# Second attention's z as two fp32r halves, its projection as three products, and a new order of the last stage

**Profiler page.** The page is one execution under the profiler, slowest core; times in us unless marked ns, Lnnn a source line. Parts: engine busy times, 40 slices in busy tenths (PEclk is TensorE's granted clock), DMA queues, the critical chain, the costliest instruction groups (busy, mean ns, idle before and its releaser), DMA issues.

```text
span 284.1 us, 8144 instructions
## 1 busy us (share of the span) xinstructions
PE 274.4 (97%) x3404; PEld 242.5 (85%) x3404; DVE 152.3 (54%) x315; ACT 150.2 (53%) x306; POOL 93.5 (33%) x114
## 2 busy tenths in 40 slices
PE   8899999999999999999999999999999989999992
PEld 4688999889999988999998899998898757889992
DVE  3668677411155441115554011555798999466684
ACT  3583677640267754036775403636569956753343
POOL 7514335610126621022662002412314675521112
PEclk9999999999999999999999999999999999999999
DMA  7823900350000171000024100200000000000012
GB/s 230 231 51 112 332 4 3 131 188 15 0 2 2 33 268 21 14 0 2 2 67 159 23 12 1 76 2 0 5 1 2 2 2 2 2 1 2 0 40 92
DMA packets 9459, 15.17 MB, mean 53 GB/s; under 512 B 3600, under 2 KB 6416, under 8 KB 9424
## 3 DMA queue, kind: packets, MB, share of 16 engines
q1 hardware_dynamic: 9280, 14.53, 15.9%
q10 hardware_dynamic: 144, 0.13, 0.1%
HBM read 12.82 MB, written 0.92 MB: 48 GB/s over the span
## 4 chain that ended last, share of the span: by engine, by line
PE 92%; ACT 2%; DMA 2%; DVE 1%; issue 1%; SPq 0%; POOL 0%; POOLq 0%
PE b_qk L1146 30%; PE b_vo L1146 30%; PE b_st L1220 5%; PE b_z L1237 5%; PE b_st L1146 3%; PE b_st L1204 2%; PE b_z L1459 2%; DMA xraw<-xT 2%; PE b_qk L1417 2%; PE b_z L1253 2%; PE b_st L1428 1%; PE b_vo L1446 1%; PE b_vo L1385 1%; PE b_z L1146 1%; PE b_vo L1488 1%; PE b_qk L1411 1%
## 5 line engine op out<-in xcount | busy, mean ns | idle before, releaser
L511 ACT COPY qkT<-b_qk 128x448 f32<-128x448 f32 x64 | 33.9, 532 | 57.3 <-PE b_qk L1146 55.1
L394 POOL TENSOR_TENSOR w_l<-raw,w_h 128x256 fp32r<-128x256 f32 (+1 forms) x43 | 41.2, 975 | 49.5 <-ACT w_h L497 49.5
L1146 PE MATMUL b_qk<-xt_h,w_h 128*128 128x448 f32 x120 | 44.4, 370 | 0.0
L1146 PE MATMUL b_qk<-xt_l,w_h 128*128 128x448 f32 x120 | 43.6, 363 | 0.0
L1146 PE MATMUL b_qk<-xt_h,w_l 128*128 128x448 f32 x120 | 43.5, 363 | 0.0
L387 POOL TENSOR_TENSOR probs<-probs,rinv 120x448 f32<-120x448 f32 x16 | 15.1, 942 | 60.9 <-DVE rinv L831 60.9
L820 DVE TENSOR_TENSOR probs<-b_st,mask 120x448 f32<-120x448 f32 x16 | 10.0, 624 | 45.5 <-PE b_st L1220 45.5
L850 DVE TENSOR_TENSOR acc<-b_vo,acc 128x512 f32<-128x512 f32 (+1 forms) x16 | 10.0, 625 | 44.4 <-PE b_vo L1146 44.4
L1146 PE MATMUL b_vo<-w_h,z_h 128*128 128x256 f32 x112 | 31.6, 283 | 0.0
L1146 PE MATMUL b_vo<-w_h,z_l 128*128 128x256 f32 x112 | 31.3, 280 | 0.0
L1146 PE MATMUL b_vo<-w_l,z_h 128*128 128x256 f32 x112 | 31.3, 280 | 0.0
(11 more groups left out here) (181 smaller groups left out, 601.1 us busy)
## 6 DMA issues: line engine op xcount, KB each, us to landing
raw<-weights SPq DMA_DIRECT2D x17, 512.0 KB, 4.2
v<-v SPq DMA_DIRECT2D x56, 16.0 KB
acc<-x SPq DMA_DIRECT2D x1, 896.0 KB, 8.0
raw<-weights SPq DMA_DIRECT2D x2, 384.0 KB, 8.0
out<-acc SPq DMA_DIRECT2D x3, 256.0 KB, 2.2
ctx_raw<-ctxT SPq DMA_DIRECT2D x2, 238.0 KB, 8.0
xraw<-xT SPq DMA_DIRECT2D x2, 224.0 KB, 3.2
xraw<-xT SPq DMA_DIRECT2D x1, 448.0 KB, 5.7
```

Of the source, the lines that this page charges most:

```text
L394: pool.tensor_tensor(cols(w_l), cols(raw), cols(w_h).bitcast(F32), ALU.subtract).then_inc(w_lo[m], 1)
L511: act.copy(dst[:, (n // 2) * HALF:(n // 2 + 1) * HALF], b_qk[n % 2][:, 0:HALF]).then_inc(qk_evac, 1)
L1146: last = pe.matmul(out_, a, b, start=(start and n == 0), stop=(stop and n == len(steps) - 1), **kw)
```

**Starting point.**

| | before |
|---|---|
| time, median of 3 | 285.68 us (285.43 to 286.5) |
| profiled execution | 285.91 us, span 284.1 us |
| PE busy | 274.4 us, 97% of the span |
| DVE / ACT / POOL busy | 152.3 / 150.2 / 93.5 us |
| granted TensorE clock | full (9 in tenths, 1.00) in every slice |
| share of PE in the chain that ended last | 92% |

**Reference program.**

```python
# cross-attention; q is [16, 56, 256], latent_kv [16, 1500, 64], of which the causal mask leaves 56 keys
qp = q @ Wq.T
kv = latent_kv @ Wkv_expand.T
k, v = jnp.split(kv, 2, axis=-1)
...
scores = jnp.where(causal, jnp.einsum('bhqd,bhkd->bhqk', qh, kh) * inv_sqrt_d, min)
attn = jax.nn.softmax(scores, axis=-1)
out = jnp.einsum('bhqk,bhkd->bhqd', attn, vh)        # z of the second attention
out = out.transpose(0, 2, 1, 3).reshape(b, sq, H)
return out @ Wout.T                                  # its projection
# around it
x = _layernorm(x + attn(x)); x = _layernorm(x + xattn(x, ctx_512)); x = _layernorm(x + ffn(x))
```

**Patch.**

- `evac_z2` still writes z to `qkT`. For each p, GpSimd then makes two fp32r parts of it (`split_z2`): a copy, and the difference of z and that copy. They go into the first half of `z_h` and `z_l`, once the first attention's last projection has read these.
- `out2` takes the two parts of z and the two parts of Wout, in three products. Wout is split together with W1 (`w1_cols` now names both), by ScalarE and GpSimd.
- `ctx_uses` gives one piece of the latent keys to each of the four units of the first group, and the wait for the spread keys moves into the second group's `values`.
- The last stage's calls are in another order on PE, VectorE, ScalarE and GpSimd.

```diff
+        z2_parts = [halves(t, 0) for t in (z_h, z_l)]
...
-        wout = raw[:, K_, :].rearrange("p (k n) -> p k n", k=KD)[:, :, 0:D]
+        wout = [t[:, K_, :].rearrange("p (k n) -> p k n", k=KD)[:, :, 0:D] for t in (w_h, w_l)]
...
         def w1_cols(t):
-            return t[:, K_, :].rearrange("p (k n) -> p k n", k=KD)[:, :, D:2 * D]
+            return t[:, K_, :]
...
         def ctx_uses(i):
-            return (range(0, 2), range(2, 3), range(3, 4), range(0))[i]
+            return range(i, i + 1)
...
+            def split_z2(p):
+                if p == 0:
+                    pool.wait_ge(o_ready, NG * 4)
+                cols = slice(p * 2 * S, (p + 1) * 2 * S)
+                pool.wait_ge(z2_evac, p + 1)
+                pool.tensor_copy(z2_parts[0][:, :, cols], z2[:, :, cols]).then_inc(z2_hi, 1)
+                pool.wait_ge(z2_hi, p + 1)
+                pool.tensor_tensor(z2_parts[1][:, :, cols], z2[:, :, cols], z2_parts[0][:, :, cols].bitcast(F32),
+                                   ALU.subtract).then_inc(z2_lo, 1)
...
             split_lo(K_, w1_cols, NG * G + 1)
+            norm2(0)
             inverse_deviation(2)
-            norm2(0)
             inverse_deviation(3)
             norm2(1)
+            split_z2(0)
             norm2(2)
+            split_z2(1)
+            norm2(3)
+            split_z2(2)
+            norm2(4)
+            inverse_deviation(4)
+            split_z2(3)
+            split_lo(O_, half(O_, 0), NG * 2 + 1)
+            split_z2(4)
+            norm2(5)
             split_lo(V_, half(V_, 0), NG * 2 + 1)
             split_lo(V_, half(V_, 1), NG * 2 + 2)
-            norm2(3)
-            norm2(4)
-            inverse_deviation(4)
-            norm2(5)
             norm2(6)
-            split_lo(O_, half(O_, 0), NG * 2 + 1)
             inverse_deviation(5)
             norm2(7)
+            split_z2(5)
+            split_z2(6)
             split_lo(O_, half(O_, 1), NG * 2 + 2)
+            split_z2(7)
...
-            pe.wait_ge(keys_spread, 4 * HG)
...
+                elif g == 1:
+                    pe.wait_ge(keys_spread, 4 * HG)
...
             def out2(p, j):
-                pe.wait_ge(z2_evac, p + 1)
-                pe.wait_ge(d_w[K_], w_landed(K_, NG))
+                pe.wait_ge(z2_lo, p + 1)
+                if j == 0:
+                    pe.wait_ge(w_lo[K_], NG * G + 1)
                 pe.wait_ge(*((out2_added, j) if j > 0 else (values_placed, 8)))
                 for i, t in enumerate(o_tiles(j)):
                     cols = slice(t * P, (t + 1) * P)
-                    for k in range(KD):
-                        mm = pe.matmul(b_z[:, 1, i * D:(i + 1) * D], z2[:, k, cols], wout[:, k, :],
-                                       start=(k == 0), stop=(k == KD - 1))
+                    mm = three(b_z[:, 1, i * D:(i + 1) * D],
+                               [(tuple(z[:, k, cols] for z in z2_parts), tuple(w[:, k, :] for w in wout))
+                                for k in range(KD)])
...
             # TensorE's list, around the second attention's end
-            out2(2, 0)
             transposes2(3)
-            scores2(6)
+            out2(2, 0)
             pv2(3)
             transposes2(4)
+            scores2(6)
             pv2(4)
+            transpose_x(4)
             scores2(7)
-            transpose_x(4)
+            hidden(0)
             out2(4, 1)
+            pe.wait_ge(d_small, 48)
+            logits(0)
             transposes2(5)
-            hidden(0)
-            pv2(5)
-            transposes2(6)
             pe.wait_ge(sub2_done, PAIRS)
             pe.wait_ge(w_lo[V_], 2 * NG + 2)
             ranks(0)
-            pe.wait_ge(d_small, 48)
-            logits(0)
-            pv2(6)
+            pv2(5)
+            transposes2(6)
             ranks(1)
```

More of the change, by code:

```diff
@@ L186, in build @@
         z2_ready, z2_evac = sem("z2_ready"), sem("z2_evac")
+        z2_hi, z2_lo = sem("z2_hi"), sem("z2_lo")
         out2_ready, out2_added = sem("out2_ready"), sem("out2_added")
@@ L700, in _ @@
             evac_xT(0, x1_low)
-            evac_xT(1, x1_low)
             split_hi(K_, w1_cols, w_landed(K_, NG))
             evac_pT(last + 2)
+            evac_xT(1, x1_low)
+            exp(last + 3)
+            evac_z_hi_unit(last + 2, 2)
             evac_q2(0)
-            exp(last + 3)
             evac_q2(1)
-            evac_z_hi_unit(last + 2, 2)
             evac_pT(last + 3)
@@ L711, in _ @@
             place_values(0)
+            place_values(1)
+            normalize(2)
+            place_values(2)
+            evac_xT(2, x1)
+            place_values(3)
+            exp2(1)
+            normalize(3)
+            evac_q2(2)
+            evac_pT2(0)
+            exp2(2)
+            place_values(4)
+            evac_xT(3, x1)
+            evac_z2(0)
+            act.wait_ge(o_ready, NG * 4)
+            split_hi(O_, half(O_, 0), w_landed(O_, NG))
+            evac_pT2(1)
+            exp2(3)
+            evac_z2(1)
+            place_values(5)
+            evac_q2(3)
+            evac_pT2(2)
+            exp2(4)
+            evac_z2(2)
+            place_values(6)
+            place_values(7)
             act.wait_ge(q2_ready, 2)
@@ L714, in _ @@
             split_hi(V_, half(V_, 1), w_landed(V_, NG))
[L715 to L737, removed]
             evac_pT2(3)
             exp2(5)
+            split_hi(O_, half(O_, 1), w_landed(O_, NG))
+            evac_pT2(4)
             evac_z2(3)
-            evac_pT2(4)
             normalize(4)
-            exp2(6)
             evac_z2(4)
             evac_xT(4, x2)
-            evac_pT2(5)
-            act.wait_ge(o_ready, NG * 4)
-            split_hi(O_, half(O_, 0), w_landed(O_, NG))
+            exp2(6)
             act.wait_ge(d_small, 48)
             relu(0)
+            exp2(7)
+            evac_pT2(5)
+            logits_exp(0)
             evac_z2(5)
+            normalize(5)
             evac_pT2(6)
-            exp2(7)
-            normalize(5)
+            evac_xT(5, x2)
+            evac_avT(0)
             evac_z2(6)
-            logits_exp(0)
-            split_hi(O_, half(O_, 1), w_landed(O_, NG))
-            evac_xT(5, x2)
             evac_pT2(7)
+            evac_z2(7)
             relu(1)
-            evac_avT(0)
-            evac_z2(7)
             normalize(6)
+            evac_xT(6, x2)
             logits_exp(1)
             evac_avT(1)
-            evac_xT(6, x2)
             relu(2)
@@ L769, in _ @@
             evac_avT(2)
+            evac_xT(7, x2)
             logits_exp(2)
-            evac_xT(7, x2)
             evac_avT(3)
@@ L776, in _ @@
             evac_avT(5)
+            evac_avT(6)
             normalize(8)
-            evac_avT(6)
             normalize(9)
@@ L1046, in _ @@
             evac_xT(0, x1_low)
+            center(last + 3)
             evac_xT(1, x1_low)
-            center(last + 3)
             row_sums(last + 3)
@@ L1054, in _ @@
             sums2(0)
-            max2(1)
+            recip2(0)
             add_o_step(LAST, 2)
             moments(0, 2, (o_added, LAST * 4 + 3))
+            max2(1)
             sub2(1)
-            recip2(0)
             add_o_step(LAST, 3)
@@ L1066, in _ @@
             recip2(1)
-            evac_xT(3, x1)
             max2(3)
@@ L1070, in _ @@
             sums2(2)
+            evac_xT(3, x1)
             recip2(2)
             max2(4)
+            sums2(3)
             sub2(4)
-            sums2(3)
             recip2(3)
+            sums2(4)
             max2(5)
-            sums2(4)
             recip2(4)
@@ L1081, in _ @@
             second_moments(0)
+            sums2(5)
             max2(6)
             sub2(6)
-            sums2(5)
             recip2(5)
+            evac_xT(4, x2)
             sums2(6)
-            recip2(6)
-            evac_xT(4, x2)
             max2(7)
             sub2(7)
+            recip2(6)
             second_sums(1)
+            add_bias(0)
             second_moments(1)
-            add_bias(0)
+            center_logits(0)
             sums2(7)
-            center_logits(0)
             recip2(7)
-            evac_xT(5, x2)
             expert_shares(0)
             weigh(0)
+            evac_xT(5, x2)
+            weigh(1)
+            evac_avT(0)
             second_sums(2)
             second_moments(2)
-            weigh(1)
             add_bias(1)
             center_logits(1)
-            evac_avT(0)
+            evac_xT(6, x2)
+            evac_avT(1)
+            second_sums(3)
+            second_moments(3)
             expert_shares(1)
             weigh(2)
-            evac_xT(6, x2)
-            second_sums(3)
-            evac_avT(1)
             weigh(3)
-            second_moments(3)
             add_bias(2)
             center_logits(2)
+            add_experts(0)
+            evac_avT(2)
+            third_moments(0)
             evac_xT(7, x2)
             expert_shares(2)
-            add_experts(0)
-            evac_avT(2)
+            weigh(4)
```

(58 more changed lines are left out.)

**Effect.** Change in run time: +0.53%.

The changed kernel takes 287.25 us (median of 7, 286.75 to 288.06) against 285.52 us for the kernel before in the same comparison (285.14 to 286.5). The ratio is 1.0053, with a 95% interval of 1.0037 to 1.0069: slower by about 1.7 us. The profiled execution took 286.75 us, its span is 285.0 us.

A forecast was written before the change was run, and what follows sets the result against it. The prediction took TensorE to bound the last stage. From 285.7 us it took off 1.0 (projection), 0.3 (latent keys) and 0.75 (waits) and added 0.8 (GpSimd): 284.45, say 284.5 us, range 282.9 to 286.7 us.

The forecast's parts named there:

- TensorE bounds the last stage: Last stage: TensorE is busy almost without a break; longer work on another engine counts only where TensorE waits for it.
- Three products are 0.28 us cheaper a step: Projection `out2`: a two-tile step takes 1.54 us instead of 1.82 us, about 1.0 us over three and a half steps.
- The latent keys save 0.3 us: First unit: one latent-key piece per unit should end TensorE's 0.27 us wait for the second piece.
- The new order fills TensorE's waits of 0.48 and 1.02 us: Around the first projection: other work fills waits for z and transposed shares; up to 1.5 us, 0.75 us counted.
- GpSimd's load gives back 0.8 us: Last stage: eight copies and subtractions add about 9 us on in-order GpSimd; late z delays scaling, costing 0.8 us.
- The strongest way to a slower kernel: Transposes and `out2` wait for GpSimd's queue, some 0.4 us for eight pairs: about 287.3 us; slower by over 0.5%: 0.16.

**Why the prediction was wrong.**

The prediction was 284.5 us (282.9 to 286.7) and most likely faster; measured were 287.25 us. The main cause of the outcome is the new order of the calls in the last stage. With the plain projection, and with the latent keys in their new places, the new order took 287.83 us and the old one 284.89 us: the order by itself costs 2.9 us (2.5 us where the clock stayed up), and 0.75 us had been counted as won by it. The largest single piece of it that was found: a tiny VectorE product, the expert shares `alpha`, runs beside GpSimd's last scaling and is held for it, 1.54 us in place of 0.18 us, and TensorE waits 0.69 us for what follows. With the last reciprocal of the softmax sums, which releases that scaling, moved behind the expert shares and nothing else changed, the kernel took 285.88 us, the time of the kernel before (285.97 us) and 1.4 us less than the changed kernel; TensorE's part of that in the traces is 0.9 us.

- *TensorE bounds the last stage, so its own work counts in full.* True for its own work, but it hid a second limit. From 210 to 240 us of the kernel before VectorE was busy 28.0 of 30 us (9.12, 9.29 and 9.62 us of ten each), and in the changed kernel 36.8 of 40 us from 210 to 250 us. So TensorE leans on an engine that has hardly any room there. With TensorE's early waits of 0.40 and 0.28 us taken away by putting the first part of the order back, its last product came only 0.20 us earlier in the trace; the kernel took 287.18 us, 0.1 to 0.5 us less than the changed kernel and within the noise of both.
- *Three products are 0.28 us cheaper a step, 1.0 us in all.* Right for a step: steps took 1.41 to 1.50 us against 1.82 us. In all it may be less. In the new order, without splits, the three products took 286.71 us and the plain projection 287.83 us, 1.1 us apart, and 0.65 us apart where the plain one kept its clock (287.36 us); TensorE's work without its waits, from the first transposes of x on, fell from 80.5 to 79.8 us. One thing was read wrongly on the way: a plain product of 256 columns leaves two records, but each takes as long as two of the twelve (1.82 us for eight, 1.41 us for twelve), so it costs nearly four fp32r products and not two passes. The sum had gone by the measured steps and did not need it.
- *The latent keys save 0.3 us.* Right in direction, and rather more: alone they took 284.89 us against 285.74 us, a ratio of 0.9963 (0.9943 to 0.9984). The wait of 0.27 us is gone; where the rest comes from is open.
- *The new order fills TensorE's waits of 0.48 and 1.02 us; half of them, 0.75 us, were counted as won.* This is the step that failed, in sign. TensorE's waits from the first transposes of x on, which open the last stage, rose from 1.8 to 4.3 us, and the order by itself costs 2.9 us. Neither the form (z in two parts, three products) nor GpSimd's load does it: with the plain projection and no splits in the new order they are 3.7 us, and the kernel took 287.83 us. The order moved VectorE's second maximum from 12.0 us behind the first transposes of x to 15.5 us, its last from 42.0 to 43.3 us, and brought `alpha` next to the scaling. A wait of the old order was read as room to be filled, and it was not asked whether the engine that the wait is for can deliver earlier.
- *GpSimd's load gives back 0.8 us, because a late z holds up the next scaling.* The load was sized well: eight copies of 0.37 us and eight differences of 0.66 us, 8.3 us, where 9 us were estimated. Without the splits of z on GpSimd the kernel took 286.71 us, so they cost about 0.5 us. That the size came out near was luck, as the way that shows is another: the list shifted so that a scaling held `veps`, a two-element step of the layer norm on VectorE, for 0.72 us in place of 0.17 us. Neither `veps` nor `alpha` was in the prediction.
- *The strongest way to a slower kernel: GpSimd falls behind and TensorE waits for it at nearly every pair, 287.3 us.* The time came out so by luck, the mechanism did not: in the last stage no wait of the changed kernel's TensorE is put down to GpSimd. Nor do the terms give that figure: eight waits of 0.4 us on 285.7 - 1.0 - 0.3 us make 287.6 us, or 286.9 us with the 0.75 us taken off. That way is real in the old order, though: the form alone, with the calls left in place, had TensorE wait 2.02 and 0.98 us for the split z and took 288.50 us.

So this order saves the 3 us of waits for the split that the old one had, and adds as many, smaller, for VectorE and ScalarE (gaps of 4.2 us with the split form in the old order, 4.3 us in the new one). How the extra gaps that remain after the swap (3.5 against 1.8 us) divide among single moved calls was not tried, and neither was another place of the splits in the old order.

**What to carry to other kernels.**

When calls are moved on an in-order engine, list for each moved VectorE instruction that takes its inputs from SBUF what GpSimd runs at that moment, above all where the instruction ahead of it is the one that releases GpSimd's work. A duration that stands out for its size (1.54 us for 16 elements) and ends with the other engine's instruction gives it away, and swapping two calls can cure it. And where a second engine is busy 9 us of 10, a wait of the busiest engine may be no room to be won by reordering: ask first whether the engine waited for can deliver earlier.

**What the runs showed of the hardware.**

- Two VectorE instructions on SBUF were held to the end of a larger GpSimd one (a scaling or the low half of a split) that started before them: `alpha` 0.18 us free, 0.46, 1.03 or 1.54 us beside one, depending on what was left of it; `veps` 0.17 us free, 0.38 to 0.87 us beside one. Beside GpSimd's `rstd` (0.70 us, two elements per partition) a VectorE difference of two SBUF inputs kept its 0.17 us. A reduction of SBUF data (1.07 to 1.09 us) and sums and products with a PSUM input (0.63 to 0.69 us) kept their durations beside GpSimd's work.
- The granted clock fell to half after a wait of 2.02 us, and after three waits of 0.29, 0.96 and 0.52 us that stood close together, for over 3 us in either case. In the changed kernel, with waits of 0.29, 0.65 and 0.52 us in the same place, the profiled execution kept the full clock there.
- The way to the first values product of the first attention, the same work in each kernel, ended 12.0 to 13.4 us into the span of the profiled executions. Differences below a microsecond are better read from a landmark behind it than from the span.
